# Cross-attention scores from two 64-row halves of the stacks, all maxima of a step behind both pairs' scores, and the first rows of maxima stored by the attention's own block

## The chip, the cores and the metric

The kernel runs on the 8 cores of one Trainium2 chip. Each core takes 4 of the 32 batches, with no exchange between cores; the metric is the device time of the slowest core in microseconds. The median of three runs before the change is 574.16 us (573.84 to 575.23). Engines in short: PE is TensorE's matmuls, PEld its weight loads, DVE VectorE, ACT ScalarE, POOL GpSimd, SP SyncE, which here only issues DMAs (SPq, its queue; ACTq, the DMAs that ScalarE issues).

## What is computed

One decoder layer in float32, on x (32, 100, 512) and a context ctx (32, 1444, 512):

```python
x = layernorm(x + self_attention(x))                  # 32 heads of 16
h = rmsnorm(x, ln_w)
q = (h @ wq.T).reshape(B, 100, 32, 16)                # 32 query heads
k, v = ctx @ wk.T, ctx @ wv.T                         # 8 key and value heads, 4 query heads share one
attn = softmax(q @ k.T / sqrt(16))                    # 100 queries x 1444 keys
x = layernorm(x + (attn @ v) @ wo.T)
x = layernorm(x + (silu(x @ gate.T) * (x @ up.T)) @ down.T)
```

## The kernel before

**Stages.** `encode` does the self-attention, the projection of the context to keys and values, and the first batch's queries. `attend` does the cross-attention, and from its line 1808 on hands over to the feed-forward. Each is one block with a program per engine; a block ends when the last engine has ended. Everything is ordered by lists that all engines walk in the same order, and by semaphores.

**Parts and steps.** The cross-attention has 8 parts (h): 4 batches of 2 halves of the heads. A part is 12 steps (k) of 120 or 121 keys; its 4 key heads are 2 pairs of 2 groups, and a group serves 4 query heads x 100 queries = 400 columns. A step computes scores transposed, keys on partitions (`scores`, line 1720, its matmul at 1731), for each pair one 120 x 800 tile in two banks; ScalarE takes the exponential (line 1830); and one step later `values` (1736) multiplies the values with it, four 17-column tiles side by side, each a float32 matmul that runs in two passes.

**Stacks.** A score must be near float32: keys and queries are split in a high and a low piece, and three products are stacked along the contraction (3 x 16 = 48 rows, `STACK`). The key stack `kst` (three slots) has group 0 in rows 0 to 47 and group 1 in 48 to 95, the query stack `qst` (two slots) has them in the same rows, each with zeros in the other group's columns. Rows 96 and 97 hold minus the maximum of each query's scores, high and low, against ones in the keys, so that the exponential needs no further subtraction. So each score matmul contracts all 128 rows.

**Maxima.** The maxima of a part are found ahead of its steps by a second score product with queries on partitions: `scores_to_reduce` (117), per part 2 pairs of 6 tiles x 3 key units of 480 columns (line 120) and a remainder of three matmuls (line 125), together 38 (`MAXIMA`). VectorE reduces each (line 1861) from one of three PSUM banks (`ps_mx`, `MX`), which outputs, projection and transposes share; `to_bank` (1682) waits until the third use before has been read. At the part's end `nmax` (1866) is turned by TensorE (`turn_maxima`, 1713), split high and low by VectorE (`split_maxima`, 1878) and stored by SyncE with six small DMAs to the query stack's rows (`load_maxima_rows`, 100, its DMAs at 105 and 106; the first part's at the end of `encode`).

**The order in a step.** `taken_by` (1547) says how many maxima are done by step s, with a lead of `LEAD` = 5 steps, `step_work` (1560) lays them out:

```python
            now = [("max", n) for n in taken(s)]
            parts = [now[0:1], now[1:2], now[2:3], now[3:]]
```

and TensorE walks: `scores(s, 0)`, parts 0 and 1, `scores(s, 1)`, part 2, `values(s - 1)`, part 3. The turning of maxima is appended to part 1; part 2 begins with the turning of a part's outputs (k = 1) and, where a batch has ended (every second part from the third on, here numbers 2, 4 and 6), with `AFTER = {2: "o_turned", 4: "proj", 6: "norm", 7: "x2_turned"}`: the output projection and its norm. `split_turned` (1910) makes the high and low pieces of the two turned tiles, both on VectorE.

**SyncE's queue** (1606 on) issues in order: the first weight pieces (1600), the third slot's key stacks (`load_keys`, 1608), the stores of the other batches' queries (1648), the second query slot (`load_queries`, 1616), more pieces, then per part keys, queries and maxima. ScalarE also squares the feed-forward's integer weights (1844) up to step 85; VectorE's maximum of these goes to memory and back as one row (1674, 1676), and the flag made of it opens the last `values` and the feed-forward.

Of the kernel before, what the change touches and what calls it, by code (L numbers as in the profile page):

```python
# [55 lines left out]
COLS = 2 * REP * SEQ  # L56
FULL, REST = divmod(COLS, P)
PER_PAIR = FULL * UNITS + 1
MAXIMA = PAIRS * PER_PAIR
# [3 lines left out]
MROW_DMAS = 2 * (PAIRS + 1)  # L63
KST_DMAS = 2 * TERMS
QST_DMAS = 2 * TERMS + TERMS
# [21 lines left out]
def load_query_stacks(queue, queries, rest_queries, qparts, b, loaded):  # L87

    for group in range(2):
        for r, kind in enumerate((0, 1, 0)):  # L90
            at = STACK * group + HD * r
            src = qparts[kind, b].rearrange("a (g d i) t -> g d a (i t)", g=2, i=REP)[group]
            cols = slice(group * REP * SEQ, (group + 1) * REP * SEQ)
            queue.dma_start(queries[at:at + HD, :, cols].bitcast(F32), src).then_inc(loaded, 16)
            if group == 1:
                rest = rest_queries[at:at + HD, :, (UNITS - 1) * REST:UNITS * REST].bitcast(F32)
                queue.dma_start(rest, src[:, :, REP * SEQ - REST:REP * SEQ]).then_inc(loaded, 16)


def load_maxima_rows(queue, queries, part, high, low, loaded):  # L100

    for r, (rows, rest) in enumerate((high, low)):
        to = queries[2 * STACK + r:2 * STACK + r + 1, part * PAIRS:(part + 1) * PAIRS, :].bitcast(F32)
        for a in range(PAIRS):
            queue.dma_start(to[:, a, 0:FULL * P], rows[a * FULL:(a + 1) * FULL, :].bitcast(F32)).then_inc(loaded, 16)
        queue.dma_start(to[:, :, FULL * P:COLS], rest[:, :].bitcast(F32)).then_inc(loaded, 16)


def maximum(n):

    h, rest = divmod(n, MAXIMA)
    pair, rest = divmod(rest, PER_PAIR)
    tile, unit = divmod(rest, UNITS)
# [170 lines left out]
def encode(nc, x, xT, ctxT, wqkv, bqk, bv, wout, bout, wqT, lnw, wkvT, head_mask, stage, xT_f, bv_b, bqk_b, mask, prob, xT_h, xT_l, w_h, w_l, xb,  # L284
           vaug, kst0, kst1, qst0, qrest0, mrow_h, mrow_l, mrest_h, mrest_l, kst1_in, kst1_ones, mrow_in, x1_out, qparts, kparts):
# [18 lines left out]
    with ExitStack() as ctx:  # L304
# [31 lines left out]
        pmax = sb("pmax", [P, PAIRS, FULL, UNITS], F32)  # L336
# [1798 lines left out]
```

## Time and profile before

| | before |
|---|---|
| median of the runs | 574.16 us |
| the profiled execution | 572.19 us |
| its span, first to last instruction of the slowest core | 570.4 us |
| spans of the 8 cores | 565.7 to 570.4 us |
| PE / DVE / ACT / POOL busy | 514.2 / 336.5 / 290.4 / 147.2 us |
| scores of the cross-attention, line 1731 | 384 matmuls, 231.4 to 480.9 us |
| maxima, line 1861 on DVE | 252 of 0.65 us and 14 remainders |
| exponentials, line 1830 on ACT | 192 of 0.84 us |

Times in rows are microseconds from the span's start, durations of one instruction are nanoseconds where a row says so. Matmuls are pipelined: a duration of 0.35 us holds the way through the array, so what a matmul costs is read from the start of the next, not from its duration. A first matmul behind an uncovered weight load has the load in its own duration.

### The profile page before, as it was taken

The page shows a single profiled execution, that of the slowest core. Times are in us where ns is not written, and L with a number is a line of the kernel's source. Part 1 is how long each engine was busy: PE and PEld are TensorE (multiplying, and loading weights), DVE is VectorE, ACT ScalarE, POOL GpSimd, SP SyncE. Part 2 cuts the span into 40 slices and gives each one's busy share as a digit, 9 for nine tenths or more (in the row PEclk, how much of TensorE's full clock was granted, in tenths as well). Part 3 has the DMA queues.
Part 4 walks back from the last instruction along what each step waited for, and adds up shares of the span by engine and source line. Part 5 has one row for each costly group of instructions (what it writes and reads, how often), then busy time and mean ns, then how long its engine had stood idle before and what let it go on. Part 6 is the DMA issues. An engine that isn't in the chain of part 4 may idle for free.

```text
span 570.4 us, 8806 instructions; the slowest of 8 cores (565.7 to 570.4 us)
## 1 busy us (share of the span) xinstructions
PE 514.2 (90%) x3209; PEld 350.9 (62%) x3209; DVE 336.5 (59%) x605; ACT 290.4 (51%) x470; POOL 147.2 (26%) x176
## 2 busy tenths in 40 slices
PE   4979888798898866999999999999999998999992
PEld 4857666577666645555556555555556443898881
DVE  3743364443476672897777878878787500533346
ACT  4302555435344120458776677767777697422222
POOL 1411958866565427111001001010000000000003
PEclk9989999799998996999999999999999999999997
DMA  8771564574762616946448182662611140222201
GB/s 233 180 222 35 155 181 124 153 144 110 120 205 85 106 56 127 94 116 120 90 85 133 57 128 60 119 116 67 121 57 56 39 123 0 78 72 56 55 2 60
DMA packets 35080, 59.02 MB, mean 103 GB/s; under 512 B 9929, under 2 KB 20874, under 8 KB 35034
## 3 DMA queue, kind: packets, MB, share of 16 engines
q1 hardware_dynamic: 29418, 48.18, 39.2%
q10 hardware_dynamic: 5616, 10.23, 6.6%
q8 instruction: 28, 0.46, 0.4%
q14 instruction: 18, 0.15, 0.1%
HBM read 49.10 MB, written 9.19 MB: 102 GB/s over the span
## 4 chain that ended last, share of the span: by engine, by line
PE 51%; DVE 4%; DMA 3%; issue 1%; ACT 1%; POOL 0%; ACTq 0%; DVEq 0%; POOLq 0%
PE c_ps_st L1731 12%; PE c_ps_pv L1745 11%; PE c_ps_mx L120 10%; DMA low_scratch<-c_size_col 3%; PE f_ps_u L1201 2%; PE f_ps_y L1221 2%; PE f_ps_u L1202 2%; PE f_ps_y L1224 2%; PE f_ps_g L1202 2%; PE f_ps_g L1201 2%; PE c_ps_mx L125 2%; PE c_ps_mx L72 1%; PE c_ps_mx L74 1%; DVE c_pmax L1861 1%; PE c_ps_mx L73 1%
## 5 line engine op out<-in xcount | busy, mean ns | idle before, releaser
L1830 ACT ACTIVATE c_prob<-c_ps_st 120x800 f32<-120x800 f32 (+1 forms) x192 | 156.6, 838 | 80.5 <-PE c_ps_st L1731 77.0
L1861 DVE TENSOR_REDUCE c_pmax<-c_ps_mx 128x1 f32<-128x480 f32 (+1 forms) x252 | 150.7, 651 | 33.2 <-PE c_ps_mx L120 32.7
L1745 PE MATMUL c_ps_pv<-c_prob,vaug 120*17 120x400 f32 (+1 forms) x768 | 83.2, 505 | 2.3 <-issue 2.3
L981 POOL TENSOR_TENSOR e_cx_l<-e_cx_f,e_cx_h 128x480 fp32r<-128x480 f32 (+1 forms) x48 | 61.2, 1284 | 26.8 <-ACT e_cx_h L752 25.8
L1731 PE MATMUL c_ps_st<-c_qst,kst 128*120 128x400 f32 (+1 forms) x144 | 40.8, 374 | 0.2
L1731 PE MATMUL c_ps_st<-qst,kst 128*120 128x400 f32 (+1 forms) x144 | 40.5, 362 | 0.0
L1731 PEld LDWEIGHTS c_ps_st<-c_qst,kst 128*120 128x120 f32 (+1 forms) x144 | 22.4, 182 | 26.5 <-issue 12.6
L1989 POOL CAST gate_h<-c_stage 128x512 fp32r<-128x512 int32 x12 | 7.3, 612 | 117.8 <-DMA c_stage<-gate 117.8
L120 PE MATMUL c_ps_mx<-kst,c_qst 96*128 96x480 f32 (+3 forms) x108 | 37.5, 399 | 0.1
L1731 PEld LDWEIGHTS c_ps_st<-qst,kst 128*120 128x120 f32 (+1 forms) x144 | 24.2, 182 | 18.0 <-issue 15.3
L752 ACT CAST e_cx_h<-e_cx_f 128x480 fp32r<-128x480 f32 (+1 forms) x36 | 21.4, 599 | 26.0 <-PE e_ps_v L634 26.0
L1285 ACT ACTIVATE f_act_g<-f_ps_g,f_gs 128x400 f32<-128x400 f32 (+2 forms) x17 | 9.1, 536 | 46.0 <-PE f_ps_g L1202 45.9
L1745 PEld LDWEIGHTS c_ps_pv<-c_prob,vaug 120*17 120x17 f32 (+1 forms) x768 | 12.8, 95 | 30.0 <-issue 17.1
L1312 DVE SCALAR_TENSOR_TENSOR f_hid<-f_ps_u,f_us,f_act_g 128x400 f32<-128x400 f32 (+2 forms) x17 | 9.5, 560 | 34.0 <-PE f_ps_u L1202 34.0
L936 DVE TENSOR_REDUCE e_pmax<-e_ps_x 128x1 f32<-128x480 f32 (+1 forms) x36 | 22.8, 654 | 8.3 <-PE e_ps_x L120 8.0
L120 PE MATMUL c_ps_mx<-kst,qst 128*128 128x480 f32 (+3 forms) x72 | 26.4, 411 | 0.7 <-DVE x2T_l L1875 0.3
L1844 ACT ACTIVATE c_squares<-c_stage 128x512 f32<-128x512 int32 x42 | 26.3, 625 | 0.0
L632 PE MATMUL e_ps_k<-e_cx_h,e_wkv_h 128*128 128x480 f32 (+1 forms) x48 | 22.5, 469 | 3.2 <-ACT e_vT L762 3.0
L120 PEld LDWEIGHTS c_ps_mx<-kst,c_qst 96*128 96x128 f32 (+1 forms) x108 | 20.1, 188 | 6.9 <-DVE c_pmax L1861 3.3
L826 DVE TENSOR_REDUCE e_smax<-e_ps_s 100x8 f32<-100x800 f32 x16 | 15.8, 986 | 13.0 <-PE e_ps_s L596 13.0
L72 PE MATMUL e_ps_x<-e_xT_h,e_w_h 128*128 128x400 f32 (+1 forms) x48 | 16.9, 352 | 6.0 <-DVE e_w_l L815 4.7
L1221 PE MATMUL f_ps_y<-f_down_h,f_hid_h 128*100 128x512 f32 x56 | 22.2, 396 | 0.0
(223 smaller groups left out, 1073.0 us busy)
## 6 DMA issues: line engine op xcount, KB each, us to landing
e_cx_f<-ctxT SPq DMA_DIRECT2D x32, 240.0 KB, 4.2
kst<-kparts_scratch SPq DMA_DIRECT2D x36, 180.5 KB, 6.4
e_cx_f<-ctxT SPq DMA_DIRECT2D x16, 242.0 KB, 3.9
f_stage<-down SPq DMA_DIRECT2D x14, 256.0 KB, 2.9
c_stage<-gate ACTq DMA_DIRECT2D x13, 256.0 KB, 3.2
c_stage<-up ACTq DMA_DIRECT2D x13, 256.0 KB, 2.9
c_stage<-down ACTq DMA_DIRECT2D x13, 256.0 KB, 2.9
e_stage<-wqkv SPq DMA_DIRECT2D x6, 512.0 KB, 5.9
```

Source lines behind the costliest of these rows:

```text
L72: nc.tensor.matmul(out, ah, bh, start=first and n == 0, stop=False)
L120: return nc.tensor.matmul(out[:, 0:UN[unit]], queries[:, tile * P:(tile + 1) * P], keys[:, U0[unit]:U0[unit] + UN[unit]], start=True, stop ...
L936: nc.vector.reduce_max(pmax[:, pair, tile, unit:unit + 1], scores[:, 0:UN[unit]], AX.X).then_inc(x_read[ring.bank(s)], 1)
L981: nc.gpsimd.tensor_tensor(cx_l[:, n % CX, 0:w], cx_f[:, n % CF, 0:w], cx_h[:, n % CX, 0:w].bitcast(F32), ALU.subtract).then_inc(cx_split, 1)
L1201: nc.tensor.matmul(out, w_high[:, cols], x2T_h[:, c, tokens], start=c == 0, stop=False)
L1202: done = nc.tensor.matmul(out, w_high[:, cols], x2T_l[:, c, tokens], start=False, stop=not low and c == CH - 1)
L1221: nc.tensor.matmul(out, hid_h[:, j % HOLD, tokens], w_high, start=opens, stop=False)
L1731: done = nc.tensor.matmul(ps_st[0:KTN[k], pair, group, 0:REP * SEQ], kst[h % SLOTS][:, pair, K0[k]:K0[k] + KTN[k]], qst[h // HALVES % QB][ ...
L1745: done = nc.tensor.matmul(ps_pv[32 * c:32 * c + VW, 0:REP * SEQ], vaug[0:KTN[k], b, k, GROUPS * part + c, :], prob[0:KTN[k], s % 2, c, :], ...
L1830: nc.scalar.activation(prob[0:KTN[k], s % 2, 2 * pair:2 * pair + 2, :], ps_st[0:KTN[k], pair, :, 0:REP * SEQ], ACT.Exp).then_inc(exp_done[ ...
L1844: nc.scalar.activation(squares[:, :], stage[:, i % STAGES, :], ACT.Square, accum_out=size[:, i - CH:i - CH + 1]).then_inc(squared, 1)
L1861: nc.vector.reduce_max(out, scores, AX.X).then_inc(mx_read, 1)
```

## The change

- `ROW` = 64: group 0 now lies in rows 0 to 47 of the stacks, group 1 in rows 64 to 111, each followed by its own two rows of maxima (48, 49 and 112, 113). A score matmul contracts rows 64g to 64g + 49 only, so the two groups of a pair are two matmuls on different halves of the array's rows. The maxima's matmuls contract all 128 rows; keys outside the stacks are ones, and the queries' rows of maxima must be zero there, so a query slot that is used again first gets zeros by two small DMAs.
- All maxima of a step stand in one place, behind both pairs' scores and ahead of the values; the turning of maxima stays between the two pairs' scores. `LEAD` is 6, and the first 12 steps take the same number each. The remainders are the last two of the 38.
- The maxima are split high and low before they are turned: on VectorE two operations more behind `nmax`, one less behind the turning. The rows are stored by 8 DMAs in place of 6.
- The query loads lose the three remainder loads; ScalarE copies the remainders in SBUF (two copies a batch).
- The high pieces of `o_turned` and `x2_turned` of all but the last batch are made by ScalarE, behind the step's exponentials.
- The first part's rows of maxima are stored as the first DMAs of SyncE in `attend` rather than the last of `encode`.
- GpSimd sets the whole third key slot to ones, and SyncE waits for this before it loads that slot.

```diff
-COLS = 2 * REP * SEQ
-FULL, REST = divmod(COLS, P)
-PER_PAIR = FULL * UNITS + 1
-MAXIMA = PAIRS * PER_PAIR
+ROW = 64
+COLS = REP * SEQ
+GROUP_FULL, GROUP_REST = divmod(COLS, P)
+FULL, REST = 2 * GROUP_FULL, 2 * GROUP_REST
+PER_PAIR = FULL * UNITS
+MAXIMA = PAIRS * (PER_PAIR + 1)
...
-MROW_DMAS = 2 * (PAIRS + 1)
+MROW_DMAS = 2 * 2 * 2
 KST_DMAS = 2 * TERMS
-QST_DMAS = 2 * TERMS + TERMS
+QST_DMAS = 2 * TERMS
...
-            at = STACK * group + HD * r
+            at = ROW * group + HD * r
...
+def copy_rest_queries(nc, queries, rest_queries, copied):
+
+    for group in range(2):
+        rows = slice(ROW * group, ROW * group + STACK)
+        first = (UNITS - 1) * REST + group * GROUP_REST
+        columns = slice(group * COLS + GROUP_FULL * P, (group + 1) * COLS)
+        nc.scalar.copy(rest_queries[rows, :, first:first + GROUP_REST], queries[rows, :, columns].bitcast(F32)
+                              ).then_inc(copied, 1)
+
+
+def load_maxima_rows(queue, queries, part, rows, rest, loaded):
+
+    for group in range(2):
+        at = ROW * group + STACK
+        to = queries[at:at + 2, part * PAIRS:(part + 1) * PAIRS, group * COLS:(group + 1) * COLS].bitcast(F32)
         for a in range(PAIRS):
-            queue.dma_start(to[:, a, 0:FULL * P], rows[a * FULL:(a + 1) * FULL, :].bitcast(F32)).then_inc(loaded, 16)
-        queue.dma_start(to[:, :, FULL * P:COLS], rest[:, :].bitcast(F32)).then_inc(loaded, 16)
+            first = (group * PAIRS + a) * 2 * GROUP_FULL
+            queue.dma_start(to[:, a, 0:GROUP_FULL * P], rows[first:first + 2 * GROUP_FULL, :].bitcast(F32)).then_inc(loaded, 16)
+            queue.dma_start(to[:, a, GROUP_FULL * P:COLS], rest[a:a + 1, :, group * GROUP_REST:(group + 1) * GROUP_REST].bitcast(F32)
+                            ).then_inc(loaded, 16)
...
-                elif step == "turn_maxima":
-                    wait_read(sp, ("turn_maxima", 0))
-                    sp.wait_ge(mrest_done, 1)
-                    load_maxima_rows(nc.sync, qst0, 0, (mrow_h, mrest_h), (mrow_l, mrest_l), mrow_in)
...
-        LEAD = 5
+        LEAD = 6
...
-            if s < KT - LEAD:
-                return MAXIMA + AHEAD + max(0, -(-(s + 1) * (MAXIMA - AHEAD) // (KT - LEAD)))
+            if s < KT:
+                return MAXIMA + AHEAD + max(0, -(-(s + 1) * ((KT + LEAD) * MAXIMA // KT - AHEAD) // KT))
...
-            parts = [now[0:1], now[1:2], now[2:3], now[3:]]
+            parts = [[], [], now, []]
...
+                elif h > 1:
+                    sp.wait_ge(k_ones[h], 1)
                 load_key_stacks(nc.sync, kst[h % SLOTS], kparts[b], part, kst_in[h % SLOTS])
...
+                if b >= QB:
+
+                    for group in range(2):
+                        at = ROW * group + STACK
+                        nc.sync.dma_start(qst[b % QB][at:at + 2].bitcast(F32), qst[b % QB][at + 2:at + 4].bitcast(F32)
+                                          ).then_inc(qst_in[b % QB], 16)
...
+            load_maxima_rows(nc.sync, qst0, 0, first_mrow, first_mrest, first_mrow_in)
             load_pieces(range(STAGES))
             load_keys(2)
...
-                rows = slice(0, P if b < QB else 2 * STACK)
...
             def turn_maxima(h):
-                pe.wait_ge(nmax_done, h)
+                pe.wait_ge(nsplit_done, h)
...
                 for group in range(2):
-                    done = nc.tensor.matmul(ps_st[0:KTN[k], pair, group, 0:REP * SEQ], kst[h % SLOTS][:, pair, K0[k]:K0[k] + KTN[k]],
-                                            qst[h // HALVES % QB][:, h % HALVES * PAIRS + pair, group * REP * SEQ:(group + 1) * REP * SEQ],
+                    rows = slice(ROW * group, ROW * group + STACK + 2)
+                    done = nc.tensor.matmul(ps_st[0:KTN[k], pair, group, 0:COLS], kst[h % SLOTS][rows, pair, K0[k]:K0[k] + KTN[k]],
+                                            qst[h // HALVES % QB][rows, h % HALVES * PAIRS + pair, group * COLS:(group + 1) * COLS],
                                             start=True, stop=True)
...
+            def turned_high(step, full, high_done, high):
+                kind, b = step
+                act.wait_ge(full, b + 1)
+                nc.scalar.copy(high, ps_mx[:, bank_of(step), 0:CH * SEQ].rearrange("p (c q) -> p c q", c=CH)).then_inc(high_done, 1)
...
+                if k == 0 and h % HALVES == 1 and h // HALVES + 1 < BATCH:
+                    rest_queries(h // HALVES + 1)
+                for kind, at in step_work(s)[2]:
+                    if kind in ("o_turned", "x2_turned"):
+                        highs[kind](at)
...
+                    nc.vector.tensor_reduce(nmax[:, :], pmax[:, h % 2], AX.X, ALU.max, negate=True).then_inc(nmax_done, 1)
+                    dve.wait_ge(nmax_done, h)
+                    nc.vector.tensor_copy(nsplit[:, :, 0, :], nmax[:, :].rearrange("p (g t) -> p g t", t=GROUP_FULL)).then_inc(nhigh_done, 1)
+                    dve.wait_ge(nhigh_done, h)
+                    nc.vector.tensor_tensor(nsplit[:, :, 1, :], nmax[:, :].rearrange("p (g t) -> p g t", t=GROUP_FULL),
+                                            nsplit[:, :, 0, :].bitcast(F32), ALU.subtract).then_inc(nsplit_done, 1)
...
-                dve.wait_ge(full, b + 1)
-                nc.vector.tensor_copy(high, turned).then_inc(high_done, 1)
+                if b == BATCH - 1:
+                    dve.wait_ge(full, b + 1)
+                    nc.vector.tensor_copy(high, turned).then_inc(high_done, 1)
...
-                nc.gpsimd.memset(kst[slot][2 * STACK:P].bitcast(F32), 1.0).then_inc(k_ones[slot], 1)
+                nc.gpsimd.memset(kst[slot][:, :, :].bitcast(F32), 1.0).then_inc(k_ones[slot], 1)
```

## Rows read from the trace of the kernel before

**Rows 1.** The page: busy time, share of the span and instructions of each engine.
```profile
PE 514.2 (90%) x3209; PEld 350.9 (62%) x3209; DVE 336.5 (59%) x605; ACT 290.4 (51%) x470; POOL 147.2 (26%) x176
```
**Rows 2.** Timeline of one step: start us, us, engine, line, operation, out<-in, shapes, count, [idle <-releaser].
```profile
304.16 0.63 PE L1731 MATMUL c_ps_st<-c_qst,c_kst 128*121 128x400 f32 x2
...
304.47 2.37 DVE L1861 TENSOR_REDUCE c_pmax<-c_ps_mx 128x1 f32<-128x484 f32 x4
304.63 0.60 PE L120 MATMUL c_ps_mx<-kst,c_qst 128*128 128x480 f32 x2
304.82 1.65 ACT L1830 ACTIVATE c_prob<-c_ps_st 121x800 f32<-121x800 f32 x2 [1.16 <-PE c_ps_st L1731]
...
305.07 0.53 PE L1731 MATMUL c_ps_st<-c_qst,c_kst 128*121 128x400 f32 x2
...
305.44 0.37 PE L120 MATMUL c_ps_mx<-kst,c_qst 128*128 128x484 f32 x1
...
305.74 0.87 PE L1745 MATMUL c_ps_pv<-c_prob,vaug 121*17 121x400 f32 x8
...
306.54 0.44 PE L1731 MATMUL c_ps_st<-c_qst,c_kst 128*120 128x400 f32 x1
```
**Rows 3.** Line 1731: duration ns min/median/max, first and last start us, by stack slots.
```profile
L1731 PE MATMUL c_ps_st<-qst,kst x144: 338/346/448, 231.4 to 395.7; 128*120 128x400 f32 x96, 128*121 128x400 f32 x48
...
L1731 PE MATMUL c_ps_st<-c_qst,kst x144: 337/346/448, 330.8 to 480.9; 128*120 128x400 f32 x96, 128*121 128x400 f32 x48
...
L1731 PE MATMUL c_ps_st<-c_qst,c_kst x48: 338/346/447, 295.5 to 329.5; 128*120 128x400 f32 x32, 128*121 128x400 f32 x16
...
L1731 PE MATMUL c_ps_st<-qst,c_kst x48: 339/346/447, 397.0 to 426.6; 128*120 128x400 f32 x32, 128*121 128x400 f32 x16
```
**Rows 4.** Timeline of PE, end of the self-attention's 32-row score tiles (line 596).
```profile
77.16 0.70 PE L596 MATMUL e_ps_s<-e_kdiag,e_qT 32*100 32x200 f32 x12
77.79 0.47 PE L72 MATMUL e_ps_x<-e_w_h,e_oT_h 128*100 128x512 f32 x1
```
**Rows 5.** Timeline of DVE, end of a part's maxima.
```profile
282.16 0.66 DVE L1861 TENSOR_REDUCE c_prest<-c_ps_mx 96x1 f32<-96x482 f32 x1
...
282.85 0.19 DVE L1866 TENSOR_REDUCE c_nmax<-c_pmax 128x12 f32<-128x36 f32 x1
```
**Rows 6.** Timeline: a copy of 128 x 400 on ACT, the subtraction on DVE.
```profile
298.46 0.49 ACT L1822 COPY c_oT<-c_ps_pv 128x400 f32<-128x400 f32 x1 [0.64 <-PE c_ps_pv L1745]
...
303.98 0.57 DVE L1917 TENSOR_TENSOR c_oT_l<-c_ps_mx,c_oT_h 128x400 fp32r<-128x400 f32 x1
```
**Rows 7.** Timeline of DVE: the residual's addition behind the projection.
```profile
310.77 0.69 DVE L1933 TENSOR_TENSOR x<-c_ps_mx,c_x 100x512 f32<-100x512 f32 x1 [2.13 <-PE c_ps_mx L74]
```
**Rows 8.** SyncE's queue at the blocks' border; the keys' landing (median us); a stretch's clock.
```profile
211.11 0.43 SPq L514 DMA_DIRECT2D kparts_scratch<-e_kp_l  x1
212.22 1.56 SPq L105 DMA_DIRECT2D qst<-mrow_h  x2
...
217.35 1.30 SPq L1600 DMA_DIRECT2D c_stage<-wo  x3
...
kparts_scratch<-e_kp_l SPq DMA_DIRECT2D x1, 240.0 KB, 3.0
...
217.50:220.00 2.50, 1.87 (x6) 1.53 (x7) 0.00 (x0) 0.00 (x0) 2.29 (x5) 0.50 0.52 129
```
**Rows 9.** Timelines of SyncE's queue and of PE: the second query slot.
```profile
244.93 3.00 SPq L94 DMA_DIRECT2D c_qst<-qparts_scratch  x4
...
252.34 0.49 PE L120 MATMUL c_ps_mx<-c_kst,c_qst 128*128 128x484 f32 x1
```
**Rows 10.** The chain that ended last, from 440 to 520, in order of time.
```profile
464.81 15.11 DMA low_scratch<-c_size_col
479.94 2.93 DMA c_size_row<-low_scratch
...
484.36 0.87 PE c_ps_pv L1745 x8
```

More of the change, by code:

```diff
@@ L92, in load_query_stacks @@
             src = qparts[kind, b].rearrange("a (g d i) t -> g d a (i t)", g=2, i=REP)[group]
[L93 to L103, printed above, removed]
-        for a in range(PAIRS):
-            queue.dma_start(to[:, a, 0:FULL * P], rows[a * FULL:(a + 1) * FULL, :].bitcast(F32)).then_inc(loaded, 16)
-        queue.dma_start(to[:, :, FULL * P:COLS], rest[:, :].bitcast(F32)).then_inc(loaded, 16)
@@ L109, in maximum @@
-def maximum(n):
-    h, rest = divmod(n, MAXIMA)
-    pair, rest = divmod(rest, PER_PAIR)
-    tile, unit = divmod(rest, UNITS)
+            queue.dma_start(queries[at:at + HD, :, group * COLS:(group + 1) * COLS].bitcast(F32), src).then_inc(loaded, 16)
+def copy_rest_queries(nc, queries, rest_queries, copied):
[5 more added lines that the diff above has]
+                              ).then_inc(copied, 1)
@@ L114, in maximum, with column @@
+def column(pair, tile):
+    group, tile = divmod(tile, GROUP_FULL)
+    return (group * PAIRS + pair) * GROUP_FULL + tile
+def maximum(n):
+    h, i = divmod(n, MAXIMA)
+    if i >= PAIRS * PER_PAIR:
+        return h, i - PAIRS * PER_PAIR, FULL, 0
+    pair, i = divmod(i, PER_PAIR)
+    tile, unit = divmod(i, UNITS)
     return h, pair, tile, unit
@@ L119, in scores_to_reduce @@
     if tile < FULL:
-        return nc.tensor.matmul(out[:, 0:UN[unit]], queries[:, tile * P:(tile + 1) * P], keys[:, U0[unit]:U0[unit] + UN[unit]],
-                                start=True, stop=True)
+        group, tile = divmod(tile, GROUP_FULL)
+        at = group * COLS + tile * P
+        return nc.tensor.matmul(out[:, 0:UN[unit]], queries[:, at:at + P], keys[:, U0[unit]:U0[unit] + UN[unit]], start=True, stop=True)
     for unit in range(UNITS):
@@ L806, in _ @@
                     nc.scalar.mul(q0_h[:, at[0], :], ps_x[:, ring.bank(s), 0:SEQ], SCALE).then_inc(q0_high, 1)
+                elif step == "max" and at[0] == MAXIMA // 2:
+                    act.wait_ge(qst0_ready, 2)
+                    act.wait_ge(qst0_in, 16 * QST_DMAS)
+                    copy_rest_queries(nc, qst0, qrest0, qrest0_copied)
         @block.vector
@@ L935, in _ @@
                     if tile < FULL:
-                        nc.vector.reduce_max(pmax[:, pair, tile, unit:unit + 1], scores[:, 0:UN[unit]], AX.X).then_inc(x_read[ring.bank(s)], 1)
+                        nc.vector.reduce_max(pmax[:, column(pair, tile), unit:unit + 1], scores[:, 0:UN[unit]], AX.X).then_inc(x_read[ring.bank(s)], 1)
                     else:
@@ L1699, in take_maximum @@
                     pe.wait_ge(k_ones[h], 1)
-                rows = slice(0, P if b < QB else 2 * STACK)
+                if n % MAXIMA == PAIRS * PER_PAIR and b > 0:
+                    pe.wait_ge(qrest_copied, 2 * b)
                 at = part * PAIRS + pair
-                scores_to_reduce(nc, ps_mx[:, bank, :], qst[b % QB][rows, at, :], qrest[b % QB][rows, at, :], kst[h % SLOTS][rows, pair, :],
+                scores_to_reduce(nc, ps_mx[:, bank, :], qst[b % QB][:, at, :], qrest[b % QB][:, at, :], kst[h % SLOTS][:, pair, :],
                                  tile, unit).then_inc(mx_full, 1)
@@ L1786, in _ @@
             pe.wait_ge(const_done, 3)
-            nc.tensor.matmul(ps_pv[:, 0:REP * SEQ], zeros[:, 0:P], zeros[:, 0:REP * SEQ], start=True, stop=True)
+            nc.tensor.matmul(ps_pv[:, 0:REP * SEQ], zeros, finite, start=True, stop=True)
             for kind, at in first:
@@ L1857, in take_maximum @@
                 if tile < FULL:
-                    out, scores = pmax[:, h % 2, pair, tile, unit:unit + 1], ps_mx[:, bank, 0:UN[unit]]
+                    out, scores = pmax[:, h % 2, column(pair, tile), unit:unit + 1], ps_mx[:, bank, 0:UN[unit]]
                 else:
@@ L1880, in split_maxima @@
                 bank = bank_of(("turn", h))
-                turned = ps_mx[0:PAIRS * FULL, bank, 0:P]
+                turned = ps_mx[0:2 * PAIRS * FULL, bank, 0:P]
                 rest = ps_mx[0:PAIRS, bank, P:P + UNITS * REST].rearrange("p (u c) -> p c u", u=UNITS)
```

104 lines of the change are left out of this document (62 added, 42 removed).

## The prediction

> **What bounds the kernel now.** I read the page's busy shares first, then a timeline of one attention step, the forms of line 1731, and the two places where TensorE stands still. TensorE is busy 90% of the span, VectorE 59%, ScalarE 51% [rows 1]. The attention's 96 steps (line 1731, from 231.4 to 480.9 [rows 3]) are nearly half of the span. In an ordinary step [rows 2] TensorE runs from 304.16 to 306.54, 2.37 us, with no wait: one pair's scores (0.47), two maxima (0.44), the other pair's scores (0.37), a maximum (0.30), the values (0.80). VectorE needs 4 reductions in 2.37, so one every 0.575 (2.37 less the 0.65 of the last, over 3), 1.73 for three. The two exponentials take 1.65 and start 0.66 after the step. So TensorE sets the ordinary step. A part of 12 steps takes 35.3 when it carries the output projection (295.5 to 330.8); the next two together take 66.2 (to 397.0), so one without it 30.9; and of the 64.1 of the first two (231.4 to 295.5) the first has 33.2 [rows 3].
>
> **1. Score halves.** A score matmul of 400 columns costs 0.183 (0.37 for two); its load is hidden except behind the values, where two cost 0.47, so 0.10 is an uncovered load [rows 2]. That 32-row tiles run side by side is shown by line 596: 12 matmuls of 0.33 each in 0.70 are three rounds of four [rows 4]. I take two 64-row tiles to do the same; bounds 0 (not side by side) and 2 x 0.183 = 0.366 saved a step; I take 0.366, as rows 4 show four at once.
> Against it stands the change of tile shape. The last round of line 596 starts at 77.53 (77.16 + 0.70 - 0.33) and the 128-row matmul at 77.79: 0.26 where a round is 0.17, and then its load of 0.10 is uncovered [rows 2, 4]. The maximum before the values shows the same, 0.30 for 0.22 [rows 2]. The old step has two such changes (into and out of the values), the new one three. The added one costs 0.09 + 0.10 = 0.19. Bounds 0 and 0.2.
> The Trainium skill, TensorEngine Tiling (Array Packing), section Tiling Modes, says that a change of the mode drains the engine while a change of the tile alone does not; it speaks against the change for 64 rows too, and by it the saving left is about 0.17.
> The new step with three maxima, from its first score: next pair 0.28, first maximum 0.55, second 0.87, third 1.09, values 1.40, next step 2.17. That is 0.20 less than 2.37.
>
> **2. All maxima in one block ahead of the values.** There are three PSUM banks for them, so the fourth use waits until the first is reduced. A maximum is reduced from 0.42 after its start (0.10 later behind an uncovered load) and frees its bank 0.65 + 0.06 later. In steps with four maxima (k = 0 and 6 of each part) the fourth waits till 0.55 + 0.52 + 0.71 = 1.78 instead of 1.31, and the step takes 2.87; before, the fourth stood behind the values and cost 0.22. TensorE's values and everything behind them wait with it.
> - k = 1, outputs turned: their two reads end at about 2.12 (VectorE 0.28 + 0.43 behind the turn), the third maximum goes at 2.2, step 3.29.
> - k = 5: both remainders are now here, 2 x 0.44 more: 3.05.
> - k = 6, maxima turned between the scores: nmax comes 0.68 after the last reduction starts and takes 0.19 [rows 5]; the two new operations of the split add about 0.42 (as the like-sized small operations there). TensorE waits 0.4, pays one shape change more, and the fourth maximum waits: 3.72.
> - - The other eight: 2.17.
> Sum without projection 2.87 + 3.29 + 3.05 + 3.72 + 8 x 2.17 = 30.3, against 30.9: 0.5 saved, a little more. These waits cover most of the gain of part 1.
>
> **3. High halves on ScalarE (k = 2 and k = 7 with projection).** VectorE did this copy itself as soon as it was free. On ScalarE it stands behind both exponentials: they start at 0.48 and 1.21, so it starts at 1.94, takes 0.49 (as the copy of the same 128 x 400), and VectorE's subtraction (0.57) ends at 3.04 [rows 6]. The third maximum and the values wait for it: 4.20 instead of 2.17 + 0.35. Twice per projection. At k = 4 the projection (2.77) is followed by three maxima, of which the third waits for the addition of 0.69 [rows 7]: 5.46, and 0.1 in the next; the norm holds k = 6 another 0.45. Sum with projection 2.87 + 3.29 + 4.20 + 2.17 + 5.46 + 3.16 + 4.17 + 4.20 + 4 x 2.17 = 38.2, against 35.3: 2.9 lost. Bounds: 35 if VectorE's backlog hides it all, 39.
>
> **4. The stored rows.** SyncE issues the six stores from 212.22 on (0.78 each of the first two), and the block ends behind them at 217.3, though the keys' last part, for which it waits too, was issued at 211.11 and landed 3.0 later [rows 8]. Without them the block ends at about 214.9: 2.4 earlier. But eight of them (0.7 each, as six of them and the block's end fill the 5.1 from 212.22; 5.5 in all) now stand ahead of SyncE's weight pieces, key loads and query stores. The piece loads begin at 214.9 + 5.5 = 220.4, where they began at 217.35: 3.1 later. The queries of the other batches are stored behind these on the same queue, and only when all have landed, at 244.93, does SyncE load the second query slot; TensorE's first maximum with it starts at 252.34, just as it has landed [rows 9]. I take the shift of the queue whole (bounds 0 and 3.1): shifted by 3.1, less 1.4 for three remainder loads that are gone (now ScalarE copies, about 0.25 each, hidden), it comes at 254.0, while TensorE would be there at 250.3. So the 2.4 gained, and perhaps half a microsecond by an earlier return of the clock (0.50 in 217.5 to 220 [rows 8]), are gone: 1.6 later than before at this maximum. From it to the second part I count 13.5 against 12.4 (four maxima in each step): 2.7 later at step 12.
> The query slot that is used again gets two small loads more on SyncE, the memory set of the third key slot covers 128 rows in the time of 32, and its wait of 3.4 us on GpSimd ends before SyncE is there: nothing each; without that cover, up to 3.
>
> **5. The end.** The last values wait for the low flag: column stored at 464.81, landed 15.11 later, read back in 2.93, values at 484.36, while the steps themselves were done 2 us before [rows 10]. Their start depends on the last square (step 85). Faster last steps give nothing here; I take this chain unchanged.
>
> **Sum.** +2.7 (to step 12), -1.5 (three parts of 0.5), +5.8 (two of 2.9), +0.9 for part 6 (+2.4 to k = 5, -1.5 where maxima are out), -0.3 to the last square: +7.6. The profiled execution took 572.19 (of the span 570.4 and 1.8 around it); with +7.6 it is 579.8. The median of the runs, 574.16, is 1.97 above it, so 581.8.
>
> **Rivals.**
> A. Faster: the change of shape into the 128-row maxima is hidden. Then each of the 78 steps behind 254 saves 0.19: -15.2, net -7.6, 566.6. Against it: rows 4. It decides below 0.19 - 7.6/78 = 0.09 per change. 0.12.
> B. The banks and copies hold less than I count (VectorE reads sooner, backlog absorbs): half of the waits of points 2 and 3 gone, some 8 us, 573.5, as likely 569 as 575. 0.20, half of it faster.
> C. The waits at 250 and at the flag are long enough that the clock falls; before, the stand at the block's end left it at 0.50 all through 217.5 to 220 [rows 8], 1.25 lost in that stretch alone; I take up to twice that at each place, 584 to 587. 0.12.
> D. The flag's landing varies and is short: the steps then end it, about -4: 578. 0.07.
> E. The halves don't run side by side, so the change doesn't do what it says: + 78 x 0.366 = 28.5: 610. 0.04.
> F. Loads of the same rows aren't hidden between the two pairs' halves: 78 x 0.1 = 7.8 more: 589.6. Against it: rows 2 show scores and maxima at 0.183 and 0.22 with such loads. 0.03.
> The rule behind F is that of the Trainium skill, TensorE: Matmul & The Clock Gate, section Part 3 on row and column tiling: a weight load overlaps a running matmul only in other row groups. This trace disagrees for full-height tiles.
> The forecast has 0.42.
>
> **How the numbers follow.** A measurement tells about 0.3%, 1.7 us, from no change. Faster: A 0.12 and half of B, 0.22. Same: the other half of B, 0.10. Slower: the rest, 0.68. The range 568 to 589 leaves out A, E and F, 0.19; the forecast's own is 578 to 585.
>
> **What would show it.** Ordinary steps of 2.17, with the maxima 0.27 behind the second scores (0.18 says A; steps of 2.5 say E); k = 0 at 2.87; in projection parts ScalarE's copy about 1.9 after the step's start and TensorE's maximum held by the subtraction till 3.1; parts of 30.3 and 38.2; the first maximum of the second query slot at 254, TensorE idle 3 to 4 us before it; the block's end at 214.9; the same 20 us from last square to last values. Wrong would make me above all a part with projection under 35.

## The result, and the profile after

The kernel after takes 595.22 us (median of 4 runs, 589.42 to 596.98), the one before 574.17 (573.84 to 575.23): ratio 1.035, 95% interval 1.0315 to 1.0386. The forecast was 581.8, with a range of 568 to 589. The direction was right, the size was not: 21 us instead of 7.6. Below, seven kernels (a, b, c, d, e, h and o) also had executions in a slower state, in which some cores show a lower granted clock; ratios leave these out, a, c, d and h are given by their other executions, and c's trace, which was taken in that state, is read in its cores 1 to 5 where nothing else is said.

The page's busy line, beside [rows 1], the chain's two lines and the cores' spans:

```profile
PE 517.4 (87%) x3209; PEld 317.1 (53%) x3209; DVE 334.6 (56%) x607; ACT 288.1 (48%) x484; POOL 147.3 (25%) x176
...
PE 41%; DVE 10%; DMA 6%; ACT 3%; issue 3%; SPq 0%; POOL 0%; ACTq 0%; DVEq 0%; POOLq 0%
```
```profile
core: us from the first to the last instruction, mean granted TensorE clock
core 0: 593.9 us, clock 0.953
...
core 2: 594.2 us, clock 0.947
...
core 6: 576.8 us, clock 0.975
```
TensorE has less to do (its weight loads went from 62% to 53% of the span) and is still busy for 3 us more. Both can hold only if the same work ran slower. The cores say the same: core 6 kept a clock of 0.975 and needs 576.8; core 2 has 0.947 and needs 594.2.

An ordinary step of core 0 (timeline: start, us, engine, line, [idle before and its releaser]), beside [rows 2]:

```profile
348.83 0.62 PE L1773 MATMUL c_ps_st<-c_qst,kst 50*121 50x400 f32 x4
...
349.32 0.84 ACT L1895 ACTIVATE c_prob<-c_ps_st 121x800 f32<-121x800 f32 x1
...
349.38 0.92 PE L141 MATMUL c_ps_mx<-kst,qst 128*128 128x480 f32 x3
...
349.90 1.79 DVE L1931 TENSOR_REDUCE c_pmax<-c_ps_mx 128x1 f32<-128x480 f32 x3 [0.41 <-PE c_ps_mx L141]
...
350.24 0.87 PE L1787 MATMUL c_ps_pv<-c_prob,vaug 121*17 121x400 f32 x8
...
351.03 0.45 PE L1773 MATMUL c_ps_st<-c_qst,kst 50*120 50x400 f32 x2
```
Four half-height scores take 0.62 and not the 0.99 of four full ones (kernel b below); maxima start at 0.55, values at 1.41, the next step at 2.20. Forecast: 0.55, 1.40, 2.17. VectorE waits 0.41 for the first of the three maxima and isn't the bound.

Step k = 7 with projection, same core:

```profile
326.11 0.56 PE L1802 MATMUL c_ps_mx<-c_ident,x 100*128 100x100 f32 x4
326.45 0.68 PE L141 MATMUL c_ps_mx<-kst,qst 128*128 128x480 f32 x2
328.72 0.49 PE L141 MATMUL c_ps_mx<-kst,qst 128*128 128x484 f32 x1 [1.59 <-DVE x2T_l L1990]
```
```profile
327.49 0.50 ACT L1875 CAST x2T_h<-c_ps_mx 128x400 fp32r<-128x400 f32 x1
```
```profile
328.09 0.57 DVE L1990 TENSOR_TENSOR x2T_l<-c_ps_mx,x2T_h 128x400 fp32r<-128x400 f32 x1 [2.11 <-ACT x2T_h L1875]
```
The step starts at 325.56, so ScalarE's copy starts 1.93 into it (forecast 1.94) and TensorE's held maximum goes 3.16 into it (forecast 3.1). What the forecast did not have is the next view, the windows of the same core (us, busy times and counts, then granted clock, DMA share, GB/s):

```profile
296.80:306.20 9.40, 7.21 (x49) 3.27 (x45) 5.98 (x13) 6.66 (x12) 0.00 (x0) 1.00 1.05 138
306.20:313.00 6.80, 6.74 (x28) 2.38 (x28) 3.49 (x7) 2.17 (x4) 0.13 (x1) 0.50 0.75 135
313.00:330.10 17.10, 14.18 (x85) 6.73 (x83) 11.04 (x25) 7.98 (x13) 2.11 (x5) 1.00 0.17 47
330.10:333.50 3.40, 3.40 (x15) 1.20 (x15) 2.05 (x4) 2.17 (x4) 0.29 (x1) 0.50 0.01 2
333.50:340.00 6.50, 6.50 (x49) 2.71 (x45) 4.44 (x8) 5.20 (x8) 0.61 (x1) 1.00 0.21 57
```
After the waits of k = 2 and of k = 7 the clock is at its lower level, 1.2 GHz: twice in this part, and TensorE, busy without a gap, gets 28 matmuls done in 6.8 us where full clock gives 49 in 6.5. Before the change no core had a single drop (a stretch at the lower level) between 224 and 558.

Lengths of the steps, as the distance between the starts of the first score matmul (before: core 0; after: core 6, fifth part, where the clock stayed up):

```
k              0    1    2    3    4    5    6    7    8  9-11   part
before      2.81 3.14 2.71 2.38 5.15 2.55 2.83 3.70 2.96  2.38   35.3
forecast    2.87 3.29 4.20 2.17 5.46 3.16 4.17 4.20 2.17  2.17   38.2
after       3.00 3.35 4.38 2.20 5.56 3.14 4.22 4.30 2.20  2.20   39.0
without projection: before 30.8, forecast 30.3, after 30.8 in every core
with it, the 16 of the third and fifth part: 39.0 in 2, 41.9 to 43.5 in 14
```

**Where the time is, core 0** (570.4 to 593.9, +23.5). This core's last keys' store was issued at 208.57, 2.5 earlier than in the run before (cores differ by that much in both kernels): -2.5. From there to step 12: 57.4 for 53.6, +3.8. Third and fifth part: +8.1 and +8.2. Seventh: +3.1. From step 84 to the last values 24.7 for 25.1, -0.4. Behind them 89.3 for 86.0, +3.3. The same stretches in cores whose clock stayed up: first part 38.0 instead of 40.4, with projection 39.0 instead of 43.4 and 43.5, seventh 33.0 instead of 34.5, the rest 86.1 (core 6). So 2.4 + 4.4 + 4.5 + 1.5 + 3.2 = 16.0 is the lower clock, and 10 are the rest, the longer steps above all, where the forecast had 7.6 in total.

### The profile page after: what moved, and what is told of

It is laid out like the page before. It is cut to its first block, busy times and chain, and to the rows that moved or that the text cites. A ratio compares the mean times of both kernels' runs of the same rounds, so it can differ in the third digit from the quotient of the medians.

```text
span 594.2 us, 8833 instructions; the slowest of 8 cores (576.8 to 594.2 us)
## 1 busy us (share of the span) xinstructions
PE 517.4 (87%) x3209; PEld 317.1 (53%) x3209; DVE 334.6 (56%) x607; ACT 288.1 (48%) x484; POOL 147.3 (25%) x176
## 3 DMA queue, kind: packets, MB, share of 16 engines
q1 hardware_dynamic: 28410, 48.19, 37.6%
## 4 chain that ended last, share of the span: by engine, by line
PE 41%; DVE 10%; DMA 6%; ACT 3%; issue 3%; SPq 0%; POOL 0%; ACTq 0%; DVEq 0%; POOLq 0%
PE c_ps_mx L141 9%; PE c_ps_pv L1787 9%; PE c_ps_st L1773 6%; DVE c_pmax L1931 4%; DMA low_scratch<-c_size_col 2%; DMA qparts_scratch<-x2T_l 2%; PE f_ps_u L1229 2%; PE f_ps_u L1230 2%; PE f_ps_y L1249 2%; PE f_ps_g L1229 2%; PE f_ps_g L1230 2%; PE f_ps_y L1252 2%; PE c_ps_mx L74 1%; DVE c_prest L1931 1%; ACT c_prob L1895 1%
## 5 line engine op out<-in xcount | busy, mean ns | idle before, releaser
L1895 ACT ACTIVATE c_prob<-c_ps_st 120x800 f32<-120x800 f32 (+1 forms) x192 | 150.4, 838 | 103.7 <-PE c_ps_st L1773 102.4
L1931 DVE TENSOR_REDUCE c_pmax<-c_ps_mx 128x1 f32<-128x480 f32 (+1 forms) x252 | 149.4, 650 | 37.3 <-PE c_ps_mx L141 37.3
L1787 PE MATMUL c_ps_pv<-c_prob,vaug 120*17 120x400 f32 (+1 forms) x768 | 88.9, 537 | 2.7 <-issue 2.7
L141 PE MATMUL c_ps_mx<-kst,c_qst 128*128 128x480 f32 (+1 forms) x108 | 38.2, 442 | 8.9 <-DVE c_oT_l L1990 3.1
L773 ACT CAST e_cx_h<-e_cx_f 128x480 fp32r<-128x480 f32 (+1 forms) x36 | 21.4, 599 | 25.1 <-PE e_ps_v L653 25.1
L141 PEld LDWEIGHTS c_ps_mx<-kst,c_qst 128*128 128x128 f32 x108 | 18.7, 196 | 23.3 <-DVE c_pmax L1931 6.6
L141 PE MATMUL c_ps_mx<-kst,qst 128*128 128x480 f32 (+1 forms) x72 | 26.2, 444 | 4.8 <-DVE c_pmax L1931 2.3
L1773 PE MATMUL c_ps_st<-c_qst,kst 50*120 50x400 f32 (+1 forms) x144 | 26.3, 415 | 2.5 <-ACT c_prob L1895 2.3
L1773 PEld LDWEIGHTS c_ps_st<-c_qst,kst 50*120 50x120 f32 (+1 forms) x144 | 11.7, 178 | 30.2 <-ACT c_prob L1895 14.9
L1773 PEld LDWEIGHTS c_ps_st<-qst,kst 50*120 50x120 f32 (+1 forms) x144 | 11.6, 197 | 27.7 <-issue 27.7
L1773 PE MATMUL c_ps_st<-qst,kst 50*120 50x400 f32 (+1 forms) x144 | 25.5, 427 | 0.0
L1252 PE MATMUL f_ps_y<-f_down_h,f_hid_l 128*100 128x512 f32 x56 | 22.0, 393 | 0.0
```

The costliest lines, as they stand in the source:

```text
L141: return nc.tensor.matmul(out[:, 0:UN[unit]], queries[:, at:at + P], keys[:, U0[unit]:U0[unit] + UN[unit]], start=True, stop=True)
L1252: done = nc.tensor.matmul(out, hid_l[:, j % HOLD, tokens], w_high, start=False, stop=last)
L1773: done = nc.tensor.matmul(ps_st[0:KTN[k], pair, group, 0:COLS], kst[h % SLOTS][rows, pair, K0[k]:K0[k] + KTN[k]], qst[h // HALVES % QB][ro ...
L1787: done = nc.tensor.matmul(ps_pv[32 * c:32 * c + VW, 0:REP * SEQ], vaug[0:KTN[k], b, k, GROUPS * part + c, :], prob[0:KTN[k], s % 2, c, :], ...
L1895: nc.scalar.activation(prob[0:KTN[k], s % 2, 2 * pair:2 * pair + 2, :], ps_st[0:KTN[k], pair, :, 0:REP * SEQ], ACT.Exp).then_inc(exp_done[ ...
L1931: nc.vector.reduce_max(out, scores, AX.X).then_inc(mx_read, 1)
```

## The experiments

Theory W: the held maxima cost their waits, and each also brings the lower clock behind it. Rival R: the clock falls for another reason, such as half-height tiles that occupy less of TensorE. Rival V: VectorE's backlog sets the long steps whatever the order. The edits of a to d, e, h, i and l are against the kernel after.

**a. VectorE makes the high halves again.**

```
-                if b == BATCH - 1:
-                    dve.wait_ge(full, b + 1)
-                    nc.vector.tensor_copy(high, turned).then_inc(high_done, 1)
+                dve.wait_ge(full, b + 1)
+                nc.vector.tensor_copy(high, turned).then_inc(high_done, 1)
...
-                for kind, at in step_work(s)[2]:
-                    if kind in ("o_turned", "x2_turned"):
-                        highs[kind](at)
```


> The changed kernel with one part undone: VectorE alone makes the high halves of the turned outputs and the turned normed rows again (steps k = 2 and k = 7 of a part with projection), ScalarE has no copy there. Theory W (waits and the clock they cost): the two steps fall from 4.3 and 4.2 us to 3.2 and 3.5, some 6 us over the three projections, and the granted clock then stays at full speed in these parts, another 8: about 581. Rival R (the waits count, the clock fell for another reason, such as the smaller score tiles): the clock drops stay, about 589.

Two executions took 582.0 and 584.7 (profiled). Steps k = 2 and 7 fall to 3.61 and 3.68, where I expected 3.2 and 3.5: the wait ahead of the held maximum at k = 7 is still 0.89, for 1.59. Parts with projection are 37.5 or 37.6 in 14 of 16, so the copy on ScalarE costs 1.4 of the 39.0, and 41.4 and 41.5 in the other two; after, 14 of 16 had the drop. With the waits nearly halved, most drops went. That speaks for W.

**d. The waits filled.** Matmuls whose result isn't read, before the held maximum:

```
+            def filler(s, n):
+                keys = kst[s // KT % SLOTS]
+                if n:
+                    pe.wait_ge(exp_done[0], s + 1)
+                for _ in range(n):
+                    nc.tensor.matmul(ps_st[:, 0, 0, 0:480], keys[:, 0, 0:P], keys[:, 0, 0:480], start=True, stop=True)
...
                 for kind, at in parts[2]:
+                    if kind == "max":
+                        filler(s, fillers(s, at))
                     fill[kind](at)
```


> The changed kernel with matmuls of 480 columns whose result nobody reads, put into the waits ahead of the held maximum: 8 each at k = 2 and k = 7 of a part with projection, 3 at k = 4, 2 ahead of the fourth maximum of a step. They write a bank of scores that is free by then. The waits end when they did, so the steps without a drop keep their 39.0 and 30.8 us. Theory W: the granted clock no longer falls in these parts, so 10 to 14 us less than the changed kernel: about 583. Rival R, or no price of the clock: 595 or a little more.

Four of the same windows on core 0:

```profile
296.80:306.20 9.40, 8.98 (x60) 4.02 (x61) 7.16 (x15) 7.60 (x12) 0.61 (x1) 1.00 0.79 121
306.20:313.00 6.80, 6.80 (x47) 3.66 (x50) 4.11 (x9) 3.42 (x7) 0.00 (x0) 1.00 1.04 144
313.00:330.10 17.10, 16.55 (x100) 9.17 (x96) 11.33 (x27) 9.04 (x16) 1.91 (x4) 1.00 0.30 75
330.10:333.50 3.40, 3.40 (x27) 1.23 (x27) 2.74 (x6) 2.17 (x4) 0.61 (x1) 1.00 0.01 4
```
The clock stays at 1.00, and all 16 parts with projection take 39.0 to 39.1: the steps are as long as they were, only the lower clock is gone. The tiles are the same, so half-height tiles alone don't lower the clock: the waits are needed for it. The three cores without any drop in the attention span 575.2 to 578.2. The execution took 587.7, where 583 was expected; what is left in the other cores lies at the second query slot and at the low flag, where nothing was filled in.

**b. Scores on all 128 rows.**

```
-                    rows = slice(ROW * group, ROW * group + STACK + 2)
+                    rows = slice(0, P)
```


> The changed kernel with the score matmuls on all 128 rows (the rows outside the half are zero in the queries, so the result is the same), everything else as changed. If the halves save what I forecast (0.37 less the 0.19 of the added shape change), an ordinary step goes from 2.20 to 2.39 and the kernel gains 14 to 17 us: about 610. Theory W says that the waits stay as long and the drops of the clock too. Rival R says that the clock stays at full speed because TensorE's full height is in use: 14 less, about 597. If the halves don't run side by side at all, nothing changes: 595.

599.54 us, ratio 1.0423 (1.0389 to 1.0457). An ordinary step of core 0:

```profile
276.76 0.99 PE L1773 MATMUL c_ps_st<-qst,kst 128*121 128x400 f32 x4
277.59 0.82 PE L141 MATMUL c_ps_mx<-c_kst,c_qst 128*128 128x480 f32 x3
278.33 0.87 PE L1787 MATMUL c_ps_pv<-c_prob,vaug 121*17 121x400 f32 x8
279.13 0.99 PE L1773 MATMUL c_ps_st<-qst,kst 128*120 128x400 f32 x4
```
2.37 instead of 2.20 (2.39 expected), a part 32.6 for 30.8 and 40.8 for 39.0. From the last score to the first maximum it is 0.18 where the shape stays and 0.27 where it changes, and the second maximum follows 0.22 and 0.32 behind the first: the 0.19 of the forecast. Parts with projection have 10 drops in all, in 10 of 16, against 26 in 14 of 16 after, and cores 0, 1 and 5 have none, though the waits are as long:

```profile
383.79 0.49 PE L141 MATMUL c_ps_mx<-c_kst,qst 128*128 128x480 f32 x1 [1.55 <-DVE c_oT_l L1990]
```
```profile
374.00:383.80 9.80, 7.58 (x46) 4.44 (x46) 5.89 (x12) 6.49 (x12) 0.00 (x0) 1.00 1.04 147
383.80:391.00 7.20, 7.20 (x41) 4.47 (x42) 3.42 (x6) 3.74 (x6) 0.52 (x1) 1.00 1.06 169
```
So a wait alone doesn't decide. Theory W, which had the drops stay, missed here, and what R says of the height may be a part of the cause; no run tells it from the longer steps. The 1.8 a part that the halves save is partly paid back in clock, and neither theory's number was met (610 and 597).

**c. The maxima in their old places, all else as changed.**

```
-            parts = [[], [], now, []]
+            parts = [now[0:1], now[1:2], now[2:3], now[3:]]
```


> The changed kernel with the maxima in their old places (first ahead of the second pair's scores, second behind the turn, third behind them, fourth behind the values); halves, stores and ScalarE's copies as changed. Two more changes of tile shape in each step: ordinary step 2.20 + 0.2 to 0.4, about 2.5, but the fourth maximum isn't waited for: k = 0 about 2.9. Theory W: the waits at k = 2 and 7 are shorter by what the first two maxima took, parts with projection near 38 instead of 39, fewer drops: 583 to 590. Rival R: drops as before, 595 to 600.

```profile
269.19 0.44 PE L1773 MATMUL c_ps_st<-qst,kst 50*121 50x400 f32 x2
269.56 0.71 PE L141 MATMUL c_ps_mx<-c_kst,c_qst 128*128 128x480 f32 x2
270.20 0.45 PE L1773 MATMUL c_ps_st<-qst,kst 50*121 50x400 f32 x2
270.58 0.48 PE L141 MATMUL c_ps_mx<-c_kst,c_qst 128*128 128x480 f32 x1
270.99 0.87 PE L1787 MATMUL c_ps_pv<-c_prob,vaug 121*17 121x400 f32 x8
271.78 0.45 PE L1773 MATMUL c_ps_st<-qst,kst 50*121 50x400 f32 x2
```
The ordinary step is 2.59: the halves in the old order are slower than no halves at all (2.37), since the shape changes five times in each step, for three times in the block and twice at full height; from the first maximum to the second pair's scores it is 0.64, where it was 0.44 [rows 2]. But the waiting steps are short: k = 1 2.97, k = 6 3.24, k = 2 2.92, k = 4 5.35, k = 7 3.07. Parts are 33.4 and 36.9, and no core has a drop from the second part to the sixth save one that entered with it. Five cores span 577 to 583, but the one execution that counts took 592.9, where W had 583 to 590; in cores 6 and 7 of the trace the clock fell behind waits of 1.5 and 2.6 for the second query slot and stayed down for 17 and 44 us, longer than in any other trace. Why so long stays open, and nothing here is built on it. ScalarE's copy is the same here, and yet k = 2 is only 0.2 longer than before and k = 7 is 0.6 shorter. In the block the turned tile and two maxima fill the three banks, and the third maximum needs the turned tile's; in the old order the turned tile comes behind the first two maxima, and the third finds a bank that has been read.

**e. Held maxima behind the values.**

```
+            if len(now) > 3:
+                parts[2], parts[3] = parts[2][:-len(now[3:])], now[3:]
+            elif h > 0 and len(now) > 2 and (k == 1 or h % HALVES == 0 and k in (2, 4, 7)):
+                parts[2], parts[3] = parts[2][:-1], now[2:]
```


> The changed kernel with the held maxima moved behind the values: the fourth maximum of a step, and the third at k = 1 of every part but the first and at k = 2, 4 and 7 of a part with projection. One more change of tile shape in those steps (0.2), but 0.8 us of values run inside the wait. Theory W (what TensorE lost is the wait of the values behind the held maximum): k = 0 near 2.9, k = 2 from 4.35 to 3.7, k = 7 from 4.35 to 3.7, part with projection 37, fewer drops: about 583. Rival V (VectorE's backlog sets these steps, so the place of the values makes no difference): 39.0 as before, with the added shape changes, 595.

575.16, ratio 1.0022 (0.9988 to 1.0056): 20 us less than the changed kernel, by one maximum's place in the steps that wait, and 8 better than expected. Parts 29.5 and 36.2 in all cores, no drop in the second to seventh; k = 0 2.62, k = 2 3.51, k = 7 3.59. V, which had 39.0, falls. The first part is 34.7 where the second query slot is there, and up to 44.2 where TensorE reaches it sooner than its loads.

**i. Each place where it is best.** Old places in the waiting steps only:

```
             parts = [[], [], now, []]
+            if h > 0 and (k in (1, 6) or h % HALVES == 0 and k in (2, 4, 7)):
+                parts = [now[0:1], now[1:2], now[2:3], now[3:]]
```


> The changed kernel with the maxima in their old places only in the steps that wait for them: k = 1 and 6 of every part but the first, and k = 2, 4 and 7 of a part with projection; all other steps with the maxima in one block. From the step lengths of the kernel with the old order (k = 1 2.97, k = 6 3.24, k = 2 2.92, k = 4 5.35, k = 7 3.07) and of the changed one elsewhere: part without projection 29.9 (30.8 now, 30.9 before the change), with it 34.8 (39.0 and 35.3). Theory W: 13 us of waits gone, no drops of the clock in those parts, 565 to 568 and faster than the kernel before. Rival R (the drops come with the smaller tiles): parts as said but drops stay, 575 to 580.

Parts 29.9 to 30.1 and 34.7 to 34.8, as expected, without a drop. The time is 573.5, ratio 1.0011 (0.9991 to 1.0032), 6 to 8 above what I expected: I had started from the one core without a disturbance, and the slowest counts. Cores 3 and 7 span 562.2 and 560.5; cores 2, 4, 5 and 6, 567.3 to 568.8: their flag's column took 13.7 to 15.3 us to land (7.8 and 8.0 in cores 3 and 7), TensorE stood for 2.9 to 4.4 and its clock fell there.

**h, j, n. SyncE's first three weight pieces later.** In h (from the kernel after) and j (from i) behind the query stores, in n (from l, below) behind the slot's loads; the edit shown is that of h and j:

```
-            load_pieces(range(STAGES))
             load_keys(2)
             for m in range(CH):
                 send_queries(m)
+            load_pieces(range(STAGES))
             load_queries(1)
```


> The changed kernel with SyncE's first three loads of weight pieces (0.77 MB) issued behind the stores of the queries instead of ahead of the keys. If the first maximum of the second query slot waits for the stores and the slot's loads, all cores show a first part of 38.0 us (38.0 to 44.9 now) and no drop of the clock at 252 to 257: 2 to 5 us less, about 591. If the clock falls there for the steps of four maxima, whatever the loads do, the drops stay and the time too: 595.

> Both edits together: the maxima in their old places in the waiting steps, and the first three weight pieces issued behind the query stores. If the first part's excess is the wait for the second query slot, all cores have a first part of 38.0 and the kernel is 2 to 5 us below the one with the mixed order alone, 561 to 565; if not, the same as that one.

> The best order, with SyncE's first three weight pieces behind the loads of the second query slot. If their 0.77 MB delay the slot, it comes some 4 us earlier (first maximum of it at most 38 us after the last keys' store is issued, 39 to 43 now), all cores have a first part of 34.7 to 36, and the time is 3 us below the best order's. If the arrival is set by the query stores themselves, it comes as before. In both cases squares may wait for their pieces and hold ScalarE: up to 5 us more.

h: 595.3 and 598.9, first part 38.4 to 45.2, drops at 253 to 255 in six cores, slot's loads issued at 246.6 on core 0 (243.5 after): nothing gained. j: 574.27, ratio 1.002 (0.9991 to 1.0048), the same as i. n: 567.46, ratio 0.993 (0.9912 to 0.9947), 3 more than l; the slot's first maximum comes 38.3 to 41.1 after the last keys' store (39.3 to 42.0 in l), 1 earlier and not 4, and four cores have new drops at 257 to 261, where TensorE waits 1.3 to 1.6 for exponentials that stand behind a square whose piece comes late (ScalarE waits 4.7 for it on core 0). The pieces are not what holds the slot; what sets the stores' landing stays open.

**l. The best order.**

```
             parts = [[], [], now, []]
+            if h > 0 and (k == 6 or h % HALVES == 0 and k in (2, 4, 7)):
+                parts = [now[0:1], now[1:2], now[2:3], now[3:]]
+            elif len(now) > 3:
+                parts = [[], [], now[:3], now[3:]]
+            elif k == 1 and h > 0:
+                parts = [[], [], now[:2], now[2:]]
```


> The changed kernel with each step's order taken from what the other runs measured: the fourth maximum of a step, and the third at k = 1, behind the values (k = 0 2.62, k = 1 2.77, first part's steps 2.62 instead of 3.00); at k = 6, and at k = 2, 4 and 7 of a part with projection, the old places; one block elsewhere. Parts: 29.0 to 29.3 without projection, 34.2 with it, the first at least 34.7. Theory W: no drop of the clock in the parts with projection; against the mixed order 3 x 0.7 + 2 x 0.6 + 0.6 = 4 us less, and up to 3.3 in the first part where the second query slot comes in time: 566 to 570, faster than the kernel before. If the slot's arrival ends the first part whatever its steps take, only the 4 us: 569 to 571, and where TensorE waits for it the clock falls.

564.42 us against 571.22 of the kernel before beside it, ratio 0.9886 (0.9869 to 0.9904): 1.1% faster than the kernel before, and 2 below the expected 566 to 570. Its windows, second to fourth part of core 0:

```profile
264.30:293.60 29.30, 29.30 (x193) 12.44 (x192) 24.74 (x48) 23.08 (x39) 2.46 (x4) 1.00 0.47 90
293.60:327.80 34.20, 34.20 (x216) 15.29 (x212) 27.53 (x54) 24.65 (x41) 3.15 (x6) 1.00 0.55 99
327.80:357.20 29.40, 29.40 (x198) 12.46 (x194) 24.66 (x48) 23.58 (x40) 2.46 (x4) 1.00 0.52 100
```
TensorE has no idle time in them, and takes 29.3 and 34.2 where it had 30.8 and 35.3 before.

**o. The slot's wait filled**, 12 matmuls ahead of its first maximum, in l.

> The best order, with 12 matmuls of 480 columns (2.6 us) whose result nobody reads ahead of the first maximum of the second query slot. If the excess of the first part is the fall of the clock after the wait for the slot, cores that wait lose the drop at 251 to 256 and gain up to 3 us; cores that don't wait lose 2.6. If it is the wait alone, the first part gets longer by up to 2.6 everywhere.

565.18, ratio 0.9894 (0.9876 to 0.9912), the same as l. But the first part, 35.6 to 40.7 in l with drops in two cores, is 36.6 to 37.3 in all eight, with none. So at this place too the lower clock follows the wait, and costs 3 to 4 in the two cores that meet it, those with the longest waits of l (2.8 and 3.0); the six that waited 0.9 to 2.0 kept their clock.

**p. l with scores on all 128 rows**, the edit of b.

> The kernel with the best order of the maxima, but with the score matmuls on all 128 rows (same result). It asks what the halves alone are worth once the waits are gone. By the steps of the two kernels with full and half height in the changed order (2.37 and 2.20; a part 32.6 and 30.8), each part gets about 1.8 longer, some 13 over the attention: 577, slower than the kernel before. If the halves' gain is hidden behind VectorE's reductions in most steps, 5 to 8 us: 570 to 572. If all that the best order won is its order and the halves give nothing, 565.

573.24, ratio 0.9982 (0.9961 to 1.0004): at full height the best order is no faster than the kernel before, and the halves are worth 1% once no held maximum waits, some 5.5 us by the two ratios. By parts 30.6 for 29.3, 34.8 for 34.2, 30.8 for 30.2, 20.8 for 19.1: 3 x 1.3 + 2 x 0.6 + 0.6 + 1.7 = 7.4 without the first part. Both lie in the 5 to 8 of the middle expectation. Probably the steps with a maximum of old place lose less at full height, as the shape stays around it; that was not taken apart.

## Why the prediction was wrong

- **Part 1, halves:** held: side by side, change of shape paid, ordinary step 2.20 for 2.17. Rivals A (0.18 to the maxima; it is 0.27), E and F fell. The Trainium skill, TensorEngine Tiling (Array Packing), section Tiling Modes, says that a change of mode drains TensorE; the trace agrees, with 0.27 for 0.18 into the maxima and, in c, 0.64 for 0.44 back to the scores.
- **Part 2, waits for banks:** right in mechanism, each term a little short: k = 0 3.00 for 2.87, k = 1 3.35 for 3.29, k = 5 3.08 for 3.05, k = 6 3.78 for 3.72, the other eight 0.03 each. A part without projection gained nothing, where I had 0.5.
- **Part 3, ScalarE's copy:** copy, subtraction and held maximum came when forecast. 39.0 for 38.2 with the clock up, so rival B, with half of these waits gone, fell. But c shows that the copy costs only where the maxima stand in one block, and by a it is 1.4 of the 3.7 that such a part gained in length.
- **Part 4, the border:** from the last keys' store to SyncE's first load of the new block 3.0 instead of 6.2, a gain of 3.2 where I had 2.4:

```profile
208.57 0.43 SPq L537 DMA_DIRECT2D kparts_scratch<-e_kp_l  x1
211.56 0.79 SPq L115 DMA_DIRECT2D qst<-mrow  x1
...
216.89 1.35 SPq L1630 DMA_DIRECT2D c_stage<-wo  x3
```
  The landing is the bound named [rows 8]; the pieces went 5.3 later than the block's end, 5.5 forecast. The slot's first maximum comes 40.2 to 43.3 after the keys' store, 42.9 forecast, and TensorE's idle time there is 0 to 2.3, not 3 to 4. From it to the second part core 6, its clock up, takes 14.8, where the forecast counted 13.5.
- **Part 5, the end:** last square to last values 19.8 on core 0, for the 20 forecast. The stand before them is 3.7 for 2.3, and the clock fell at its end: 3.2 behind them that rival C had.
- **The step that failed is the sum's term for the parts with projection, +5.8 (two of 2.9).** It priced each held maximum at the length of its wait and put the lower clock behind it at nothing; the clock was left to rival C, at two other places and with 0.12. On core 0 the two parts measured +8.1 and +8.2: 7.4 by their steps (39.0 for 35.3, twice) and 8.9 by the clock. The term for part 6, +0.9, measured +3.1, of which 1.5 is the clock. TensorE has six gaps over 0.8 us on core 0 between 232 and 480: one of 1.3 in the first part, ahead of a fourth maximum that VectorE holds, and five of 1.5 to 1.6 at k = 2 and 7. They end at 254.5, 306.3, 328.7, 380.6, 401.6 and 455.1, and the clock falls at 255.0, 306.2, 330.1, 381.3, 401.8 and 456.4; the trace before has none of either in that stretch. d fills the gaps of these parts and leaves their steps as long, and the drops go. Of the 16.0 us of clock, 10.4 lies behind the waits of part 3, where no rival looked; the other 5.6, in the first part and at the flag, is about the 5 that C had at most.

The Trainium skill, TensorE: Matmul & The Clock Gate, section "A second HAM failure mode: psum-queue depth-cycling", tells of a kernel whose short idle times between groups of matmuls, as it cycles through PSUM banks, come often enough to let the clock fall and rise. The trace agrees: three banks, waits of 1.5 to 1.6 us, 14 of 16 parts with a drop. Weighed before, it would have been the rival to give the larger chance.

## What to carry to other kernels

When an edit puts a wait on TensorE, price it twice: once by its length, once by the work that would run at the lower clock behind it, and look for a neighbour that can stand ahead of the waiting instruction; here moving one maximum behind the values was worth 20 us. A saving of tile height pays only where the shape changes seldom: group by shape in the steps that don't wait, and keep the old mixture in those that do.

## Not expected of the hardware

Behind gaps of 1.3 to 1.6 us, each between stretches of dense matmuls, TensorE's clock mostly fell to 1.2 GHz; the same gaps filled, it stayed at 2.4. The length of a gap doesn't decide it: with full-height scores (b) gaps of 1.5 brought no drop in three cores, and the kernel before stood for 2.3 and 1.9 at the flag on cores 0 and 1 and kept its clock. The low flag's small store, 128 numbers from one column, lands 7.9 to 15.6 us after its issue on the cores of one run (6.7 to 15.1 before), and that alone decides by up to 4 us when a core ends its attention.
